# Recurrent attention's projections: new order of products, second decay products in two row halves, mixing products in pairs

**Trace summary.** One profiled execution on the slowest core, in us unless ns is written; L12 is line 12 of the kernel. 1 busy time (PEld: TensorE's weight loads), 2 busy tenths in 40 slices (PEclk: granted clock), 3 DMA queues, 4 the chain that ended last, 5 costly groups with the idle time before them and its releaser, 6 DMA issues.

```text
span 1022.7 us, 17417 instructions
## 1 busy us (share of the span) xinstructions
PE 766.9 (75%) x5987; PEld 469.3 (46%) x5987; DVE 636.2 (62%) x1331; ACT 492.6 (48%) x1097; POOL 407.2 (40%) x488
## 2 busy tenths in 40 slices
PE   5896387787487666899999999679998756624886
PEld 3663033234365454455555555423332455514885
DVE  3244999997824566577777777554445898721332
ACT  4665766542266654676767676242335132420111
POOL 3006266663100003788888888310000231334553
PEclk8997599999799776899999999878998868656998
DMA  9623850003488520233333333000002100015884
GB/s 266 230 83 119 202 171 0 1 0 108 142 253 255 171 92 1 63 106 109 101 114 103 109 105 112 13 0 11 11 10 71 43 2 4 1 47 212 278 273 142
DMA packets 64758, 105.76 MB, mean 103 GB/s; under 512 B 7914, under 2 KB 47980, under 8 KB 64448
## 3 DMA queue, kind: packets, MB, share of 16 engines
q1 hardware_dynamic: 59888, 83.79, 27.8%
q0 software_dynamic: 4816, 21.26, 5.9%
HBM read 72.35 MB, written 33.14 MB: 103 GB/s over the span
## 4 chain that ended last, share of the span: by engine, by line
PE 29%; POOL 13%; issue 12%; DVE 12%; ACT 5%; DMA 5%; POOLq 1%; SPq 1%; DVEq 0%; ACTq 0%
PE psum L1474 7%; POOL arena L1141 6%; POOL arena L1133 4%; PE psum L1836 3%; DMA arena<-sorted 3%; PE psum L578 3%; DVE arena L1701 3%; PE psum L1494 2%; DMA keys<-ring 2%; PE psum L582 2%; PE psum L1846 1%; POOL sorted L1783 1%; PE psum L1535 1%; DVE arena L1707 1%; PE psum L263 1%
## 5 line engine op out<-in xcount | busy, mean ns | idle before, releaser
L1275 ACT ACTIVATE arena<-psum,arena 128x257 f32<-128x257 f32 x256 | 119.2, 471 | 69.5 <-DVE arena L1309 69.5
L1141 POOL TENSOR_TENSOR arena<-arena 128x512 f32<-128x512 f32 x128 | 133.1, 1040 | 41.3 <-DVE arena L1316 41.3
L247 POOL TENSOR_TENSOR ln_rstd<-ln_var,neg_half 128x4 f32<-128x4 f32 x32 | 32.4, 1013 | 255.3 <-DVE ln_var L223 254.4
L632 POOL TENSOR_TENSOR arena<-arena 128x1024 f32<-128x1024 f32 x32 | 75.4, 2357 | 56.6 <-DVE arena L803 35.2
L1193 PE MATMUL psum<-constants,arena 128*128 128x128 f32 x512 | 84.9, 289 | 15.4 <-POOL arena L1141 13.3
L1309 DVE TENSOR_REDUCE arena<-psum 128x2 f32<-128x514 f32 x128 | 87.9, 688 | 13.5 <-PE psum L1183 13.0
L1183 PE MATMUL psum<-ring,arena 64*128 64x257 f32 x512 | 91.5, 435 | 4.2 <-POOL arena L1133 2.7
L1461 POOL TENSOR_TENSOR arena<-arena 128x1024 f32<-128x1024 f32 (+3 forms) x16 | 19.3, 1208 | 172.8 <-DVE arena L1707 172.8
L1193 PEld LDWEIGHTS psum<-constants,arena 128*128 128x128 f32 x512 | 54.3, 142 | 64.3 <-POOL arena L1141 45.0
L803 DVE TENSOR_TENSOR_SCAN arena<-arena,psum 128x1024 f32<-128x1024 f32 x32 | 73.1, 2286 | 2.8
L1474 PE MATMUL psum<-ring,weights 128*128 128x512 f32 (+2 forms) x128 | 67.7, 660 | 7.1 <-ACT ring L1615 5.4
(11 more groups left out here) (294 smaller groups left out, 1709.8 us busy)
## 6 DMA issues: line engine op xcount, KB each, us to landing
ring<-keys SPq DMA_DIRECT2D x64, 386.0 KB, 3.0
arena<-in_ctxT SPq DMA_DIRECT2D x16, 516.0 KB, 5.5
keys<-ring SPq DMA_DIRECT2D x16, 516.0 KB, 9.7
ring<-in_ctxT SPq DMA_DIRECT2D x16, 516.0 KB, 4.2
keys<-ring SPq DMA_DIRECT2D x64, 129.0 KB, 3.8
keys<-ring SPq DMA_DIRECT2D x8, 512.0 KB, 5.0
keys<-v_tok SPq DMA_DIRECT2D x8, 512.0 KB, 5.0
sorted<-blank SPq DMA_DIRECT2D x1, 2967.0 KB, 11.3
```

The source lines that it names most:

```text
L632: pool.tensor_tensor(b_hc[q % 4], b_c[q % 4], b_h[q % 2], ALU.mult).then_inc(sem("b_hc"), 1)
L1141: pool.tensor_tensor(d_p[j % 2][:, cs, 0:KB * P], d_p[j % 2][:, cs, 0:KB * P], d_rs[j % 2][:, cs].unsqueeze(2).broadcast_to([P, 2, KB * P] ...
L1275: ins = act.activation(d_p[j % 2][:, c, 0:K2], bank[c][:, 0:K2], ACT.Exp, bias=d_nmax[j % 2][:, c:c + 1], accum_out=d_sum[j % 2][:, c:c + 1])
```

**Old kernel.**

- median of 3 runs: 1024.29 us (1022.52 to 1025.88)
- profiled execution: 1024.54 us, span in the trace 1022.7 us
- TensorE (PE) busy: 766.9 us, 75% of the span
- VectorE (DVE) busy: 636.2 us, 62%
- ScalarE (ACT) busy: 492.6 us, 48%
- mean granted TensorE clock: 0.879 of full speed
- first and last start of the projections' products (L1474): 685.8 and 780.1 us

**Reference program.**

```python
def _L1_attn_ref(hidden_states, ...):              # B, T, D = 64, 32, 128; H = 4 heads
    x = hidden_states
    shifted = jnp.pad(x, ((0, 0), (1, 0), (0, 0)))[:, :-1]
    delta = shifted - x
    xl = jnp.tanh((x + delta * xp_mu) @ xp_W1.T)   # 160 wide: five groups of 32
    xl = xl.reshape(B, T, 5, -1)
    W2 = xp_W2.reshape(D, 5, -1)
    x5 = jnp.einsum('blnr,hnr->blnh', xl, W2) + x_bias
    mur, muw, muk, muv, mug = (x5[:, :, i] for i in range(5))
    r = (x + delta * mur) @ r_W.T                                   # 512 wide
    w = jnp.tanh((x + delta * muw) @ w_A.T) @ w_B.T + w_b           # 64 wide, then 512
    k = (x + delta * muk) @ k_W.T                                   # 512 wide
    v = (x + delta * muv) @ v_W.T                                   # 128 wide
    g = jnp.tanh((x + delta * mug) @ g_A.T) @ g_B.T + g_b           # 64 wide, then 128
    w = -jnp.exp(w)
    o = rwkv6_scan(r, k, v, w, bonus)
    ...
```

**Modification.**

- The units of a chunk come in the order w, r, g, v, k.
- The four second products of the decay (w) are issued behind the four products of r, and the second product of the gate (g) behind those of k. Before, each stood right behind its first product and the tanh.
- The first weight of the decay, 64 columns, is laid out twice beside itself, so that its product and the tanh fill 128 rows. The second weight is stored in two row halves (heads 0 and 1 in rows 0 to 63, heads 2 and 3 in rows 64 to 127), and the products are issued in the order 0, 2, 1, 3, so that neighbours read different halves of the rows.
- The mixing products are issued two at a time, ahead of the products of every second unit. Those of r, w, k and v have rows 0, 32, 64 and 96 onwards; that of g has rows 0 to 31.

VectorE's and ScalarE's instructions keep their number and shapes, but for the decay's tanh, which now has 128 rows.

```diff
--- before.py
+++ after.py
@@ -48,7 +48,7 @@
          ("winT", 256), ("wdtT", 128), ("wBCT", 96), ("woutT", 128),
          ("w1T", 512), ("w2T", 512),
          ("xq", 128), ("xk", 128), ("xv", 128), ("xo", 128),
-         ("rW1T", 160), ("rW2Ta", 128), ("rW2Tb", 128), ("rrT", 512), ("rwAT", 64), ("rwBT", 512),
+         ("rW1T", 160), ("rW2Ta", 128), ("rW2Tb", 128), ("rrT", 512), ("rwAT", 128), ("rwBT", 256),
          ("rkT", 512), ("rvT", 128), ("rgAT", 64), ("rgBT", 128), ("roT", 128), ("router", 8)]
 
 VCOLS = [("bq", 1), ("bv", 1), ("bin", 2), ("bdt", 1), ("alog", 16), ("Dskip", 1),
@@ -1379,7 +1379,7 @@
         flat = ring[:, :, :].rearrange("p a b -> p (a b)")
         e_delta, e_xlA = flat[:, 0:T], flat[:, T:2 * T]
         e_xi = [flat[:, 2 * T + i * CH:2 * T + (i + 1) * CH] for i in range(2)]
-        e_tan = [flat[0:64, 2 * T + (2 + i) * CH:2 * T + (3 + i) * CH] for i in range(2)]
+        e_tan = [flat[:, 2 * T + (2 + i) * CH:2 * T + (3 + i) * CH] for i in range(2)]
         e_xlB = xn_tok[:, :, :].rearrange("p t d -> p (t d)")
         e_vl = [v_left0] + [flat[:, i * HT:(i + 1) * HT] for i in range(4)]
         e_kl = [e_vT[:, i * HT:(i + 1) * HT] for i in range(2)]
@@ -1387,25 +1387,24 @@
         e_at = [[a[:, h * CH:(h + 1) * CH] for h in range(RH)] for a in (flat[:, 2 * T:3 * T], e_xlB)]
         e_w = xnT[:, :]
         MIX = ("r", "w", "k", "v", "g")
-        units = [(c, n) for c in range(NC) for n in range(5)]
+        ORDER = ("w", "r", "g", "v", "k")
+        units = [(c, MIX.index(kind)) for c in range(NC) for kind in ORDER]
 
         outs = []
-        for q, (c, n) in enumerate(units):
-            if MIX[n] == "r":
-                outs += [(q, "r", h, "act") for h in range(RH)]
-            elif MIX[n] == "k":
-                outs += [(q, "k", h, "dve") for h in range(RH)]
-            elif MIX[n] == "w":
-                outs += [(q, "wA", 0, "act")] + [(q, "w", h, "act") for h in range(RH)]
-            elif MIX[n] == "v":
-                outs += [(q, "v", 0, "dve"), (q, "vt", 0, "act")]
-            else:
-                outs += [(q, "gA", 0, "act"), (q, "g", 0, "act")]
+        for c in range(NC):
+            q = 5 * c
+            outs += [(q, "wA", 0, "act")] + [(q + 1, "r", h, "act") for h in range(RH)]
+            outs += [(q, "w", h, "act") for h in (0, 2, 1, 3)]
+            outs += [(q + 2, "gA", 0, "act"), (q + 3, "v", 0, "dve"), (q + 3, "vt", 0, "act")]
+            outs += [(q + 4, "k", h, "dve") for h in range(RH)] + [(q + 2, "g", 0, "act")]
         out_count = []
         seen = {"act": 0, "dve": 0}
         for o in outs:
             seen[o[3]] += 1
             out_count.append((o[3], seen[o[3]]))
+        first_out = {}
+        for o, (q, _, _, _) in enumerate(outs):
+            first_out.setdefault(q, o)
         tan_index = {}
         for q, kind, _, _ in outs:
             if kind in ("wA", "gA"):
@@ -1497,16 +1496,31 @@
                     pe.matmul(bank[q % 2], w("rW2Tb", rows=32), chunk(e_xlB, c)[0:32, :],
                               start=True, stop=True).then_inc(sem("e_x5"), 1)
 
+            def decays(q):
+                pe.wait_ge(sem("e_left_act"), out_count[first_out[q]][1])
+                tan = e_tan[tan_index[q] % 2]
+                for h in (0, 2, 1, 3):
+                    rows = slice(64 * (h // 2), 64 * (h // 2) + 64)
+                    product(w("rwBT")[rows, h % 2 * P:(h % 2 + 1) * P], tan[rows, :])
+
+            def gates(q):
+                pe.wait_ge(sem("e_left_act"), out_count[first_out[q]][1])
+                product(w("rgBT", rows=64), e_tan[tan_index[q] % 2][0:64, :])
+
             mixing(0)
+            mixing(1)
             for q, (c, n) in enumerate(units):
-                if q + 1 < len(units):
-                    mixing(q + 1)
                 pe.wait_ge(sem("e_xi"), q + 1)
+                if q % 2:
+                    for later in (q + 1, q + 2):
+                        if later < len(units):
+                            mixing(later)
                 xi = e_xi[q % 2]
                 kind = MIX[n]
-                if kind in "rk":
-                    for h in range(RH):
-                        product(w("rrT" if kind == "r" else "rkT", h * P, (h + 1) * P), xi)
+                if kind == "w":
+                    product(w("rwAT"), xi)
+                elif kind == "g":
+                    product(w("rgAT"), xi, 64)
                 elif kind == "v":
                     product(w("rvT"), xi)
                     e, n = out_count[o[0] - 6]
@@ -1517,15 +1531,12 @@
                     ins.then_inc(sem("e_out"), 1)
                     o[0] += 1
                 else:
-                    product(w("rwAT" if kind == "w" else "rgAT"), xi, 64)
-                if kind in "wg":
-                    pe.wait_ge(sem("e_left_act"), out_count[o[0] - 1][1])
-                    tan = e_tan[tan_index[q] % 2]
-                    if kind == "w":
-                        for h in range(RH):
-                            product(w("rwBT", h * P, (h + 1) * P, rows=64), tan)
-                    else:
-                        product(w("rgBT", rows=64), tan)
+                    for h in range(RH):
+                        product(w("rrT" if kind == "r" else "rkT", h * P, (h + 1) * P), xi)
+                if kind == "r":
+                    decays(q - 1)
+                elif kind == "k":
+                    gates(q - 2)
 
             pe.wait_ge(sem("e_left_act"), seen["act"])
             pe.wait_ge(sem("e_left_dve"), seen["dve"])
@@ -1612,7 +1623,8 @@
                        .then_inc(sem("e_left_act"), 1)
                 elif kind in ("wA", "gA"):
 
-                    act.activation(e_tan[tan_index[q] % 2], src[0:64, :], ACT.Tanh).then_inc(sem("e_left_act"), 1)
+                    rows = slice(0, P if kind == "wA" else 64)
+                    act.activation(e_tan[tan_index[q] % 2][rows, :], src[rows, :], ACT.Tanh).then_inc(sem("e_left_act"), 1)
                 elif kind == "w":
                     act.activation(head_chunk(e_e, h, c), src, ACT.Exp, bias=vec("wb", h))\
                        .then_inc(sem("e_left_act"), 1)
@@ -2013,7 +2025,8 @@
         "w1T": g["L0_ffn_w1"].T, "w2T": g["L0_ffn_w2"].T.reshape(4, P, D).transpose(1, 0, 2).reshape(P, 512),
         "xq": g["L1_xattn_w_q"][:, order], "xk": g["L1_xattn_w_k"][:, order], "xv": g["L1_xattn_w_v"], "xo": g["L1_xattn_w_o"],
         "rW1T": g["L1_attn_xp_W1"].T, "rW2Ta": g["L1_attn_xp_W2"].T[0:128], "rW2Tb": g["L1_attn_xp_W2"].T[128:160],
-        "rrT": g["L1_attn_r_W"].T, "rwAT": g["L1_attn_w_A"].T, "rwBT": g["L1_attn_w_B"].T,
+        "rrT": g["L1_attn_r_W"].T, "rwAT": np.tile(g["L1_attn_w_A"].T, 2),
+        "rwBT": g["L1_attn_w_B"].T.reshape(64, 2, 2 * P).transpose(1, 0, 2).reshape(P, 2 * P),
         "rkT": g["L1_attn_k_W"].T, "rvT": g["L1_attn_v_W"].T, "rgAT": g["L1_attn_g_A"].T,
         "rgBT": g["L1_attn_g_B"].T, "roT": g["L1_attn_o_W"].T, "router": g["L1_ffn_router_w"]})
     V = packed(VCOLS, P, {
```

**Predicted.** The prediction took TensorE to bound the projections: 7 us from tanh holes, 3 to 7 from row halves, 4 to 8 from mixing, less some 3 given back, made 11 to 19, taken as 13; forecast 1011 us, range 1004 to 1019.

**Outcome.** The edit saved 2.4% of the run time.

The changed kernel takes 999.7 us in the median (995.76 to 1000.53, 6 runs) against 1024.65 us (1019.12 to 1029.94, 6 runs) before: a ratio of 0.9756, 95% interval [0.9726, 0.9785], some 25 us less.

A forecast was written before the change was run, and what follows sets the result against it.

The forecast's parts named there:

- TensorE as the bound: In the projections, TensorE was said to be the limit, busy for 22.64 of 24 us at full granted clock.
- The holes at the tanh: Decay and gate, four chunks: eight gaps of about 0.9 us behind first products, now filled, 7 us less.
- The pairs: Projections: overlapping products on different rows save 3 to 7 us in the decay's second products, 4 to 8 in mixing.
- the sum of 13 us: Whole projections stage: all savings less what is given back, 11 to 19 us, taken as 13 for partial overlap.
- Some 3 us given back to VectorE's inputs: At r and v, TensorE should wait 0.4 to 0.8 us for VectorE's inputs, some 3 us in all.
- The granted clock: In the projections, only a danger: falling to half for one chunk more, as part of the way to about 1027 us.
- The other side: Projections: pairs run one after the other, waits eat filled gaps, half clock one chunk more; about 1027 us; slower 0.04.

**Why the direction was right and the gain too small.**

**The main cause.** The stage of the projections went from 98.8 to 75.6 us, 23.2 of the kernel's 25 us, because TensorE bounds it and its sequence became shorter. At full granted clock two chunks took 45.28 us before and 34.98 after. Runs with parts undone split the 10.30 us: the new order 2.88 (45.28 to 42.40 with it alone), the row halves 3.42 (42.40 to 38.98 with the mixing pairs still undone), the mixing pairs 4.00 (38.98 to 34.98). That the parts add is shown from the other side: with the row halves alone undone, the two chunks grew by 3.43 us, a slow stretch of 1.69 taken out. Over the stage that is 5.8 us for the order, 6.8 for the halves and 7.0 for the pairs (nine of the ten, as the first two mixing products had been issued together before): 19.6 us. Some 3.5 more come from the clock, below.

**TensorE as the bound: right.** Before, it was busy for 22.64 of 24 us, and with the new order alone for all 42.40 of 42.40.

**The holes at the tanh, filled by other products, 7 us: right in kind, a little too large.** The trace of before had eight waits of 0.7 us and the drain of the pipe; with the order alone, 5.8 us were gained at full clock, and with the second products put back behind their firsts, pairs kept, 4.4 us were lost. An estimate for the shortfall is 0.2 us at each hole, which is what a change between shapes of products adds elsewhere in this stage (a mixing slot of 1.05 us against 0.86): the hole may have hidden one. No run isolates this.

**The pairs, 3 to 7 us for the decay's products in two row halves and 4 to 8 for the mixing products, taken low "as overlap may be partial": the step that failed.** In the sum of 13 us both together stood for 9 us (13 less 7, plus the 3 given back); they brought 13.8. They overlap fully. The prediction read it off products of 257 columns of an earlier stage, two products in 0.70 us, and compared that with 1.0 us for one behind the other. It missed what one such product takes alone: two records, the second 0.21 us (half of 0.43) behind the first and 0.43 long, so an estimated 0.64 us. Two in 0.70 is about one product's time. The trace of before even held the case itself, in the first two mixing products of the stage:

```profile
683.09 1.13 PE L1494 MATMUL psum<-ring,weights 32*128 32x512 f32 x4 [1.16 <-ACT xn_tok L1601]
...
708.58 1.12 PE L1494 MATMUL psum<-ring,weights 32*128 32x512 f32 x2
```

Four records (r's and w's, rows 0 to 31 and 32 to 63) in 1.13 us, and two of a single product in 1.12. A sum from these rows would have been some 6.9 us for the halves (eight pairs that save 0.86 each) and above 7 for the mixing, where a pair also saves a change between shapes: a slot of 1.05 us instead of two, in seven pairs, as the first of the eight was issued together before as well. The pair of r and g, both on rows 0 to 31, is the control: 1.91 us. The Trainium skill says the same in TensorE: Matmul & The Clock Gate, Part 3: Packing small matmuls: products in different row groups run concurrently, in about the time of one; 1.13 against 1.12 us agrees. The Trainium skill's page TensorEngine Tiling (Array Packing), Key Properties, says that a change of tiling mode drains TensorE; the trace agrees, as a mixing slot between products of 128 rows takes 1.05 us where products of one shape follow every 0.86.

**Some 3 us given back to VectorE's inputs: too much.** Two waits of 0.56 us for v, 1.1 us together, are all that is new in the list of waits. Each input needs 1.44 us behind its mixing, but the longer runs of products, r with the decay behind it, k with the gate behind it, hide most of that.

**The granted clock: nothing in the sum, seen only as a danger, and 3.5 us of the gain.** In the kernel before, the granted clock fell to half, 1.2 of 2.4 GHz, during two runs of r's eight records (5.40 us against 3.70 for k's eight at full clock, a mean clock of 0.68), and a third time between 697 and 704 us (a mean of 0.54):

```profile
685.84 5.40 PE L1474 MATMUL psum<-ring,weights 128*128 128x512 f32 x8 [1.63 <-DVE ring L1670]
...
692.22 1.07 PE L1474 MATMUL psum<-ring,weights 128*64 128x512 f32 x2
...
713.49 5.40 PE L1474 MATMUL psum<-ring,weights 128*128 128x512 f32 x8
...
726.30 3.70 PE L1474 MATMUL psum<-ring,weights 128*128 128x512 f32 x8
```

```profile
697.00:704.00 7.00, 7.00 (x9) 2.20 (x8) 2.16 (x4) 1.23 (x2) 0.00 (x0) 0.54 0.00 0
```

The first of r's rows lost 1.7 us. From the decay's first product of the first chunk to that of the second it took 27.65 us (692.22 to 719.87) against 22.64 for the next chunk: 5.0 more, the 1.7 of r's second row among them. Together that is 6.7 us. The changed kernel fell to half speed only at the start of the stage:

```profile
682.09 1.84 PE L1473 MATMUL psum<-ring,weights 128*128 128x512 f32 x2 [1.63 <-DVE ring L1682]
...
710.92 1.07 PE L1473 MATMUL psum<-ring,weights 128*64 128x512 f32 x2
```

From its first product of the decay to the gate of the second chunk it took 28.83 us (682.09 to 710.92), and 25.66 for the same work two chunks on (720.24 to 745.90), 3.2 less. With 19.6 us of shorter sequence the difference of 3.5 makes 23.1, against 23.2 measured. All four runs with a part undone kept the new order of units; each lost about 3 us at the start too, and two of them another 1.7 us near 750 us of the span. So all five traces with that order lost less than the one trace of before, but it is not shown that the change caused it: one execution of the kernel before is too few to compare.

**How far each step was off.** The gain was 12 us above the 13 forecast. The pairs are 4.8 of these (13.8 against 9), the holes less the waits 1.8 (5.8 against 7 less 3), the clock 3.5, and 1.8 lie outside the stage, in code that is the same. With every part of the sequence at its measured size, 1024.3 less 19.6 us would have given about 1005, just inside the range. What carried the time below the range is the clock and the rest outside the stage; the prediction's sum had neither, and that part of the gain is luck.

**The other side did not come.** The prediction's worst case, 1027 us, asked for pairs one after the other, waits that eat the holes, and half the clock for one chunk more. The pairs overlapped, the new waits came to 1.1 us, and the clock took 3.2 us from the stage where it had taken 6.7.

**What to carry to other kernels.**

Before a product that uses a part of TensorE's rows is costed, look in the same trace for two neighbours on different rows and compare them with one product alone, both with their drain: if the records' count doubles and the time does not, the overlap is full, and the saving is half of the products' slots. A hole at a short ScalarE step on TensorE's own chain can be filled with a product that does not depend on it; TensorE then stays busy until VectorE's inputs come late. When several parts of a change act on one busy engine, measure them as the length of a repeated period at one granted clock: here the parts and the clock then added up to the measured gain of the stage within 0.1 us, while the time of the whole kernel before spread over more than 10 us.

**What of the hardware was not expected.**

Two float32 products in different rows lose nothing measurable side by side (1.13 us for two mixing products, 1.12 for one), although each of them is two records that follow each other. Where the two mixing products of a pair read different tiles (g and v), the trace shows how: the first records of both start together, then the second records of both, although the program issues one product whole and then the other. The changed kernel's timeline:

```profile
721.43 0.69 PE L1496 MATMUL psum<-xn_tok,weights 32*128 32x512 f32 x1
...
721.43 0.69 PE L1493 MATMUL psum<-ring,weights 32*128 32x512 f32 x1
...
721.96 0.59 PE L1496 MATMUL psum<-xn_tok,weights 32*128 32x512 f32 x1
721.97 0.59 PE L1493 MATMUL psum<-ring,weights 32*128 32x512 f32 x1
```

Had the second product waited for the first one's second record, a pair would have cost one and a half products. By that estimate the four second products of the decay would have taken five slots of 0.43 us, about 2.2 us, and the change of shape on top; they took 1.93 with it.
